# Two wide attentions of a decoder stack: per-head score matmuls in row tiles instead of masked keys

## The edit

`softmax_attention` and its two calls go; a new function `wide_attention` does both. Its unit is the whole sequence: 16 score matmuls of 32 rows, four row tiles side by side, from unspread keys, into four banks that one sequence fills. The maximum comes in two halves (first call), or in one with a subtraction into SBUF and one exponential of all heads (second call). The sums are two adds on GpSimd, a reduction on VectorE. Keys and values are projected into the banks `turned[0]` and `turned[1]` that the turned probabilities use; q, the turned x and the turned inverse share `misc`.

```diff
-def softmax_attention(nc, d, keep, tag, head_dim, scale, *, cross=False, ...):
...
+def wide_attention(nc, d, keep, tag, scale, *, cross):
+    count, D, chunks = SEQS, 32, 4
+    keys, W, in_k = (CTX, 80, C) if cross else (S, S, E)
...
+        half, quarter = sb("half", [S, HEADS, W // 2]), sb("quarter", [S, HEADS, W // 4])
...
+        score = bank("score", [S, HEADS, S])
+        turned = [bank(f"turned{i}", [S, 4, S]) for i in range(2)]
+        out_b, misc = bank("out", [E, chunks, S]), bank("misc", [S, 4, S])
...
+        def pT_copied(eng, n, c):
+            eng.wait_ge(sem["pT_second" if c > 1 else "pT_first"], n * 2 + c % 2 + 1)
...
+            def halve(n, p):
+                pool.wait_ge(sem["probs_ready"], n + 1)
+                reach(pool, sem["quartered"], n)
+                pool.tensor_tensor(half[:], prob[p][:, :, 0:W // 2], prob[p][:, :, W // 2:W], ALU.add)\
+                    .then_inc(sem["halved"], 1)
+                pool.wait_ge(sem["halved"], n + 1)
+                reach(pool, sem["inv_step"], 2 * n)
+                pool.tensor_tensor(quarter[:], half[:, :, 0:W // 4], half[:, :, W // 4:W // 2], ALU.add)\
+                    .then_inc(sem["quartered"], 1)
...
+            def slot(n, p):
+                halve(n, p)
+                if cross and within(n, 3, count):
+                    stage_context(n + 3, 1 - p)
+                if within(n, -2, count):
+                    root(n - 2, p)
+                    store_sum(n - 2, p)
+                residual_base(n, p)
+                if within(n, 4, count):
...
+            def project_k(n, p):
+                if cross:
+                    pe.wait_ge(sem["kin_ready"], n + 1)
+                for c in range(chunks):
+                    mm = pe.matmul(turned[0][:, c, 0:keys], wk[:, c, :], kin[p][:], start=True, stop=True)
+                mm.then_inc(sem["k_ready"], 1)
+            def project_v(n, p):
+                pe.matmul(turned[1][0:keys].rearrange("p c s -> p (c s)"), kin[p][:], wv[:], start=True, stop=True)\
+                    .then_inc(sem["v_ready"], 1)
+            def scores(n, p):
+                pe.wait_ge(sem["q_copied"], n + 1)
+                pe.wait_ge(sem["k_copied"], n + 1)
+                reach(pe, sem["shifted" if cross else "probs_ready"], n)
+                for c in range(chunks):
+                    for j in range(4):
+                        mm = pe.matmul(score[:, 4 * j + c, 0:keys], qT[p][32 * j:32 * j + 32, c, :],
+                                       kT[p][32 * j:32 * j + 32, c, :], start=True, stop=True,
+                                       tile_position=(32 * j, 0), skip_group_check=True)
+                mm.then_inc(sem["scores_ready"], 1)
+            def turn_probs(n, p, c):
+                if c == 0:
+                    pe.wait_ge(sem["probs_ready"], n + 1)
+                if c > 1:
+                    pT_copied(pe, n, c - 2)
+                elif c == 0 and within(n, 2, count):
+                    pe.wait_ge(sem["k_copied"], n + 3)
+                elif c == 1 and within(n, 1, count):
+                    pe.wait_ge(sem["v_copied"], n + 2)
+                else:
+                    pT_copied(pe, n - 1, c + 2)
+                for j in range(4):
+                    mm = pe.transpose(turned[c % 2][0:keys, j, :], prob[p][:, 4 * j + c, 0:keys], ident[:])
+                mm.then_inc(sem["probs_turned"], 1)
+            def weigh(n, p, c):
+                pT_copied(pe, n, c)
+                if c == 0:
+                    pe.wait_ge(sem["v_copied"], n + 1)
+                    reach(pe, sem["r_ready"], n)
+                for j in range(4):
+                    mm = pe.matmul(out_b[32 * j:32 * j + 32, c, :], vd[p][:, 128 * c + 32 * j:128 * c + 32 * j + 32],
+                                   pT[c % 2][:, j, :], start=True, stop=True,
+                                   tile_position=(0, 32 * j), skip_group_check=True)
+                mm.then_inc(sem["pv_done"], 1)
...
+            def out_product(n):
+                pe.wait_ge(sem["oT_ready"], n + 1)
+                for c in range(chunks):
+                    mm = pe.matmul(out_b[:, 0, :], oT[:, c, :], wo[:, c, :], start=(c == 0), stop=(c == chunks - 1))
+                mm.then_inc(sem["y_ready"], 1)
+            def slot(n, p):
+                if within(n, 1, count):
+                    scores(n + 1, 1 - p)
+                if within(n, 3, count):
+                    reach(pe, sem["invT_copied"], n)
+                    pe.wait_ge(sem["q_copied"], n + 3)
+                    turn_x(n + 3, 1 - p)
+                if within(n, -1, count):
+                    out_product(n - 1)
+                turn_probs(n, p, 0)
+                turn_probs(n, p, 1)
+                if within(n, 3, count):
+                    project_q(n + 3, 1 - p)
+                weigh(n, p, 0)
+                turn_probs(n, p, 2)
+                weigh(n, p, 1)
+                turn_probs(n, p, 3)
+                weigh(n, p, 2)
+                if within(n, 3, count):
+                    project_k(n + 3, 1 - p)
+                weigh(n, p, 3)
+                if within(n, 2, count):
+                    project_v(n + 2, p)
+                if within(n, 3, count):
+                    pe.wait_ge(sem["q_copied"], n + 4)
+                else:
...
+            def copy_xT(n, p):
+                act.wait_ge(sem["x_turned"], n + 1)
...
+            def copy_q(n, p):
+                act.wait_ge(sem["q_ready"], n + 1)
+                reach(act, sem["scores_ready"], n - 1)
+                act.activation(qT[p][:], misc[:], ACT.Copy, scale=scale).then_inc(sem["q_copied"], 1)
+            def copy_k(n, p):
+                act.wait_ge(sem["k_ready"], n + 1)
+                reach(act, sem["scores_ready"], n - 1)
+                act.activation(kT[p][:], turned[0][:, :, 0:keys], ACT.Copy).then_inc(sem["k_copied"], 1)
...
+            def exps(n, p):
+                reach(act, sem["probs_turned"], (n - 1) * 4)
+                reach(act, sem["halved"], n - 1)
+                if cross:
+                    act.wait_ge(sem["shifted"], n + 1)
+                    i = act.activation(prob[p][:, :, 0:keys], prob[p][:, :, 0:keys], ACT.Exp)
+                else:
+                    for h in range(HEADS):
+                        if h % 8 == 0:
+                            act.wait_ge(sem["max_ready"], 2 * n + h // 8 + 1)
+                        i = act.activation(prob[p][:, h, :], score[:, h, :], ACT.Exp, bias=negmax[p][:, h:h + 1])
+                i.then_inc(sem["probs_ready"], 1)
...
+            def slot(n, p):
+                if within(n, -1, count):
+                    copy_invT(n - 1)
+                if within(n, 2, count):
+                    copy_k(n + 2, p)
+                if within(n, 1, count):
+                    copy_v(n + 1, 1 - p)
+                if within(n, 3, count):
+                    copy_xT(n + 3, 1 - p)
+                if cross:
+                    copy_pT(n, p, 0)
+                    copy_pT(n, p, 1)
+                if within(n, 1, count):
+                    exps(n + 1, 1 - p)
+                if within(n, 3, count):
+                    copy_q(n + 3, 1 - p)
...
+            def maxima(n, p):
+                dve.wait_ge(sem["scores_ready"], n + 1)
+                reach(dve, sem["probs_ready"], n - 1)
+                if cross:
+                    dve.tensor_reduce(negmax[p][:], score[:, :, 0:keys], AX.X, ALU.max, negate=True)\
+                       .then_inc(sem["max_ready"], 1)
+                else:
+                    for h in (0, 8):
+                        dve.tensor_reduce(negmax[p][:, h:h + 8], score[:, h:h + 8, :], AX.X, ALU.max, negate=True)\
+                           .then_inc(sem["max_ready"], 1)
+            def shift(n, p):
+                dve.wait_ge(sem["max_ready"], n + 1)
+                reach(dve, sem["probs_turned"], (n - 1) * 4)
+                reach(dve, sem["halved"], n - 1)
+                dve.tensor_tensor(prob[p][:, :, 0:keys], score[:, :, 0:keys], copy_bcast(negmax[p][:], keys), ALU.add)\
+                   .then_inc(sem["shifted"], 1)
+            def copy_pT(n, p, c):
+                dve.wait_ge(sem["probs_turned"], n * 4 + c + 1)
+                reach(dve, sem["pv_done"], n * 4 + c - 1)
+                if cross:
+                    i = dve.tensor_copy(pT[c % 2][:], turned[c % 2][0:keys])
+                else:
+                    i = dve.tensor_tensor(pT[c % 2][:], turned[c % 2][:],
+                                          future[:].unsqueeze(1).broadcast_to([S, 4, S]), ALU.mult)
+                i.then_inc(sem["pT_second" if c > 1 else "pT_first"], 1)
+            def inverse(n, p):
+                dve.wait_ge(sem["quartered"], n + 1)
+                dve.tensor_reduce(sums[:], quarter[:], AX.X, ALU.add).then_inc(sem["inv_step"], 1)
+                dve.wait_ge(sem["inv_step"], 2 * n + 1)
+                reach(dve, sem["inv_ready"], n)
```

(32 more changed lines are left out.)

716 lines of the change are left out of this document (186 added, 530 removed).

## The program it belongs to

```python
def _mha(x, y, ..., causal):
    xn, yn = _ln(x, lnx_g, lnx_b), _ln(y, lny_g, lny_b)
    q = jnp.einsum('bsc,hcd->bhsd', xn, wq)
    k = jnp.einsum('btc,hcd->bhtd', yn, wk)
    v = jnp.einsum('btc,hcd->bhtd', yn, wv)
    a = jax.nn.softmax(jnp.einsum('bhsd,bhtd->bhst', q, k) * D ** (-0.5), axis=-1)
    if causal:
        a = a * (jnp.arange(t)[None, :] > jnp.arange(s)[:, None])
    o = jnp.einsum('bhst,bhtd->bhsd', a, v).transpose(0, 2, 1, 3).reshape(...)
    x_out = x + o @ li1_w + li1_b
    ...
```

## The kernel as it stood

| what | value |
|---|---|
| median of 3 runs | 7514.87 us (7513.99 to 7515.98) |
| the profiled execution, its span | 7514.85 us, 7513.1 us |
| PE, DVE, ACT, POOL busy, share of the span | 85%, 68%, 57%, 43% |
| mean granted TensorE clock | 0.924 |
| first wide attention, scores from / norms of the last sequence by | about 2898 us / 3645 us |
| second wide attention, about | 3965 us to 4662 us |
| L1573, maximum over 8 heads, 128x1024 (stage l1_attn, l2_attn) | 1219 ns |
| L1207, half-sums on POOL, 128x1024 (the same stages) | 2357 ns |
| L505 ACTIVATE and its ACTIVATION_READ_ACCUMULATOR (both wide attentions) | 353 ns and 213 ns, x2048 each |

### One profiled run, no edit

How to read it: one execution, slowest core, us unless ns; L and a number is a source line. 1 busy time by engine, 2 the same in 40 slices (tenths; PEclk the granted TensorE clock), 3 DMA queues, 4 the chain that set the end, 5 groups by cost and what they waited for, 6 DMA issues and landing times. The chain is left out here.

```text
span 7513.1 us, 170949 instructions
## 1 busy us (share of the span) xinstructions
PE 6377.0 (85%) x48948; PEld 4068.7 (54%) x49235; DVE 5105.6 (68%) x12163; ACT 4268.8 (57%) x14948; POOL 3222.2 (43%) x3945
## 2 busy tenths in 40 slices
PE   6998888887958865999919999899878888988995
PEld 5665555676845533666616666555434444444663
DVE  4885677541147777777366666677558888887787
ACT  3772666533546644777516776322247787777662
POOL 3663677427548874222242222300123333332666
PEclk7999999668979987999959999999999999999996
DMA  1003000003420000000000000000000000000000
GB/s 32 3 3 61 0 0 0 5 28 95 141 64 0 0 1 7 0 0 0 4 8 5 0 0 4 13 0 0 12 10 0 0 0 0 0 0 2 3 3 24
DMA packets 126863, 99.40 MB, mean 13 GB/s; under 512 B 35209, under 2 KB 107149, under 8 KB 126177
## 3 DMA queue, kind: packets, MB, share of 16 engines
q1 hardware_dynamic: 117601, 80.39, 4.3%
q0 software_dynamic: 9088, 16.88, 0.6%
HBM read 65.86 MB, written 33.18 MB: 13 GB/s over the span
## 5 line engine op out<-in xcount | busy, mean ns | idle before, releaser
L3792 ACT ACTIVATE l_attn_prob<-l_attn_score,l_attn_negmax 128x128 f32<-128x128 f32 x2048 | 731.0, 383 | 150.4 <-DVE l_attn_negmax L3919 150.2
L505 ACT ACTIVATE l2x_a_prob<-l2x_a_score,l2x_a_negmax 128x128 f32<-128x128 f32 (+1 forms) x2048 | 681.4, 353 | 80.3 <-DVE l2x_a_negmax L623 80.1
L3672 PE MATMUL l_attn_score<-l_attn_kd,l_attn_qk 128*128 128x512 f32 x1024 | 525.1, 595 | 0.0
L3792 ACT ACTIVATION_READ_ACCUMULATOR l_attn_prob<-l_attn_score,l_attn_negmax 128x1 f32 x2048 | 454.1, 222 | 0.0
L1483 ACT ACTIVATE l_attn_pT<-l_attn_turned 128x512 f32<-128x512 f32 x448 | 255.3, 626 | 342.7 <-PE l_attn_turned L1334 342.7
L348 PE MATMUL l2x_a_score<-l2x_a_kd,l2x_a_qT 128*128 128x512 f32 (+1 forms) x1024 | 439.2, 511 | 0.0
L505 ACT ACTIVATION_READ_ACCUMULATOR l2x_a_prob<-l2x_a_score,l2x_a_negmax 128x1 f32 x2048 | 436.6, 213 | 0.0
L3919 DVE TENSOR_REDUCE l_attn_negmax<-l_attn_score 128x4 f32<-128x512 f32 x512 | 350.2, 684 | 123.4 <-ACT l_attn_prob L3792 99.0
L3684 PE MATMUL l_attn_turned<-keep_ident,l_attn_prob 128*128 128x128 f32 x2048 | 335.9, 287 | 106.0 <-ACT l_attn_prob L3792 105.8
L977 ACT ACTIVATE l_xattn_pT<-l_xattn_turned 77x512 f32<-77x512 f32 x512 | 290.0, 591 | 177.0 <-PE l_xattn_turned L878 177.0
L1573 DVE TENSOR_REDUCE l_attn_negmax<-l_attn_score 128x8 f32<-128x1024 f32 x256 | 301.5, 1219 | 129.7 <-PE l_attn_score L1309 73.5
(11 more groups left out here) (551 smaller groups left out, 18432.6 us busy)
## 6 DMA issues: line engine op xcount, KB each, us to landing
l_moe_we<-in_l_moe_wu SPq DMA_DIRECT2D x78, 256.0 KB, 2.8
moe_rows<-keep_blank SPq DMA_DIRECT2D x1, 10062.0 KB, 60.3
l_moe_rows<-moe_rows SPq DMA_DIRECT2D x78, 129.0 KB, 2.8
l_moe_xT<-moe_back SPq DMA_DIRECT2D x32, 256.0 KB, 3.3
out<-keep_x SPq DMA_DIRECT2D x1, 4096.0 KB, 15.9
moe_back<-l_moe_xT,l_moe_rows POOLq DMA_INDIRECT x156, 2.9
l_xattn_kin<-in_ctxT SPq DMA_DIRECT2D x128, 19.2 KB, 1.9
l_moe_wd<-in_l_moe_wd SPq DMA_DIRECT2D x1, 2304.0 KB, 8.9
```

The lines of the kernel that those rows point to most:

```text
L505: e = act.activation(prob[c % 2][:, j, :], logits[:, j, 0:keys], ACT.Exp, bias=negmax[c % 2][:, j:j + 1], accum_out=sums[p][:, head:head + 1])
L3672: pe.matmul(score[b][:], qk[p][:, 0, :], kd[:, c, :, :], start=True, stop=False, skip_group_check=True)
L3792: i = act.activation(prob[b][:, j, :], score[b][:, j, :], ACT.Exp, bias=negmax[b][:, j:j + 1], accum_out=sums[p][:, b, 4 * j + c:4 * j + c ...
```

## On the chip

The kernel now needs 1.4% less time.

| what | before | changed |
|---|---|---|
| median (range), 4 runs each | 7515.42 us (7513.99 to 7518.73) | 7413.07 us (7402.59 to 7437.96) |
| ratio, 95% interval | | 0.9858 (0.9842 to 0.9874) |
| the profiled execution, its span | 7514.85 us, 7513.1 us | 7402.59 us, 7400.8 us |
| PE, DVE, ACT, POOL busy, share of the span | 85%, 68%, 57%, 43% | 84%, 68%, 54%, 46% |
| period of a sequence, first / second attention | 11.67 / 10.87 us | 10.39 / 9.99 us |

The change is faster by 1.4%, about half of the 205 us that were forecast; 7413 lies above the range. The period of a sequence is the time from one scaling of the attention's output to the next on VectorE; it is the mean of two neighbours, since even and odd sequences of the changed kernel differ by 0.18 us.

The account below looks back on a forecast made before the run. TensorE was taken to bound both wide attentions; periods near 9.8 and 9.6 us save 64 x (1.9 + 1.25) = 200 us, giving a forecast of 7310 us, range 7215 to 7400.

Parts of the forecast that it names:

- What bounds the kernel: Both wide attentions: TensorE sets the pace, busy 197.1 and 197.5 of 200 us; no other engine passes 158.
- What the scores give: Score matmuls: TensorE spared 2.3 us per sequence in the first attention, 1 us (about 2.1 to 1.1) in the second.
- The sum: Both attentions' time saved: 64 x (1.9 + 1.25) = 200 us less, from 1.9 us per first, 1.25 per second sequence.
- The new waits: First attention: some 0.4 us of new waits; second: old waits between units go about as new ones come.
- the half-sums: Work of 2.4 us and more, moved to a GpSimd that was busy 54 of 200 us.
- The way to the other side: Both attentions: serial chain through in-order queues runs to 12 us per sequence, about 7600 us; chance of slower 0.03.

Follow-up runs that it names:

- the last experiment: Changed kernel with GpSimd's add held, residual before subtraction, first attention's second half of maxima behind two copies, norm behind the last copy: 7347.48 us (7345.73 to 7367.64).

## Review

### Why the prediction was right in direction and half the size

**The main cause.** The time fell because the score matmuls of 32 rows, four row tiles at once, hold TensorE about a third as long. With the row tiles undone and all else of the rewrite kept, the kernel took 7594.57 us in one run, 73 us more than the kernel before on the same chip. By the periods (the time from one sequence to the next) the tiles are worth 2.23 us a sequence in the first attention and 0.70 in the second: 64 x 2.93 = 188 us. The rest of the rewrite gave back about 75 of them, in new waits and at the stages' ends, and most of that the forecast had not counted.

**What bounds the kernel, right.** The prediction said that TensorE sets the pace in both attentions. Before, it was busy 197 of 200 us in both.

**What the scores give, right for TensorE in both, for the period in the first only.** The prediction said that TensorE is spared 2.3 us a sequence in the first attention and 1 us in the second. Between the run without the tiles and the changed kernel its scores went from 3.43 to 1.10 us and from 2.08 to 1.06 us, as forecast. The second was scaled by columns for the old form alone; that sixteen matmuls with 77 columns take hardly less than with 128 was foreseen. But the period gained 2.23 and only 0.70 us. In the second attention the rows show one place where the difference goes: without the tiles the output product starts 0.11 us behind the turning of x, with them 0.47 to 0.66 us behind it, when VectorE's scaling is done. The sum went further and took 1.25 us for the second attention, though it let old and new waits cancel there: no row of it gives the 0.25. What the rest of the rewrite gave there is 0.18 us.

**The new waits, the step that failed.** The prediction allowed "some 0.4 us of new waits in the first attention", in the second none on balance, and came to periods "near 9.8 and 9.6 us". They are 10.39 and 9.99. In the first attention the rest of the rewrite costs 0.95 us a sequence. More than half of that is one collision that the prediction did not see, although it named the half-sums that move to GpSimd: it counted them as work for an idle engine. GpSimd's add of 2.36 us runs just when VectorE copies the inverse sums, the copy takes 1.40 us instead of 0.43, and TensorE waits. With the add held back until the copy was done, and nothing else changed, the copy took 0.43 us, the period fell to 9.87 us and the kernel to 7374.96 us. The Trainium skill states the rule on the page "SBUF — State Buffer", section "Who interferes with whom": a copy on VectorE can take the pair of ports that it shares with GpSimd, whoever starts first holds it for the whole instruction, and the other "fully blocks". The trace agrees in the main: the copy that started inside the add ended 0.28 us behind it, and where it started with no add running it took 0.43. As 0.28 is less than 0.43, a part of the copy's time did not wait for the add's end.

The other waits that were found come from VectorE's order. Its list puts the next sequence's maxima, 2.3 us, or 2.9 us with the subtraction, ahead of what TensorE needs now. With the residual taken ahead of the subtraction alone the second period fell by 0.26 us (7388.18 us). With this, the held add, the second half of the maxima put off and the norm behind the last copy, the periods were 9.72 and 9.73 us and the kernel took 7347.48 us. So the forecast periods were nearly within reach, and most of what lay between were waits in other engines' lists. Of the 0.95 us in the first attention the collision explains 0.52 and the last edits 0.15; the remaining 0.28 no run took apart.

**Filling and draining, left out of the sum.** The forecast took 64 periods. 64 x 1.28 = 82 us and 64 x 0.88 = 56 us would be saved, but the stages got shorter by 69 and 44: 25 us went at their ends. Some 15 of them are the draining: in the old kernel the last two sequences of the first attention took 9.15 and 5.61 us; in the new one the last five take 10.0 to 10.8 us each, close to a full period, and the second attention shows the like. About 7 are the filling: the first scaling comes 28.6 instead of 26.1 us behind the first copy of x, and in the second attention 41.2 instead of 36.2 us behind the last context copy. The last 2 are one period too many, as 64 sequences have 63 distances. That the cause is the whole-sequence chain, which is as long when it runs alone, is argued and was not tested.

**The account.** Against the 202 us of the forecast's sum, 64 x 0.62 = 40 us are missing in the first attention's period (1.28 us saved instead of 1.9), 64 x 0.37 = 24 in the second's (0.88 instead of 1.25) and 25 at the ends, which leaves 113; the profiled executions differ by 112. Told by cause: tiles -188; the rest of the rewrite +61 (0.95 x 64) in the first attention and -12 (0.18 x 64) in the second; the ends +25; together -114. These terms are differences of the same periods and stretches, so that they add up is no test of them. The run without the tiles is one: its profiled execution is 192 us longer than the changed kernel's, against the 188.

**The way to the other side.** The prediction's way to end slower was a serial chain of scores, maxima, exponentials, copy of q, turned inverse and scaling of 12 us a sequence. The periods are 10.39 and 9.99 us, so this did not happen. The waits that were found are links of that chain and of VectorE's list; that the chain as a whole sets the period no run shows.

### What to carry to other kernels

Before work is moved to an idle GpSimd, look at which VectorE operations will run at that moment: here an add that costs nothing by GpSimd's own load tripled a VectorE copy on the path (0.43 to 1.40 us), and one more wait, in the right place, made the kernel faster. When TensorE's work shrinks inside a fixed order, go through every in-order list and ask what each operation now waits for, and count the pipeline's ends beside its period. To see what a rewrite is worth, put its one expensive idea back alone: here the idea earned some 190 us and its surroundings cost about 75.

### What the runs showed of the hardware

The sixteen matmuls of 32 rows are 32 records, each about 0.27 us long, within 1.17 us, while the 8 records of the output product, of four matmuls of 128 rows with as many columns each, take 1.16 us: the row tiles run side by side. The Trainium skill says so on the page "TensorEngine Tiling (Array Packing)", section "Key Properties": different tiles can load weights and multiply in parallel. The trace agrees. The gain over four matmuls of 128 rows and 512 columns is less than fourfold: 1.10 us against 3.43 us, a factor of 3.1.

In the old kernel a collision the other way round shows in the rows, though no run took it apart: GpSimd's copy of x took 0.79 us. It began just behind a VectorE multiplication of two operands:

```profile
3208.40 0.68 DVE L600 TENSOR_TENSOR l2x_a_kd<-l2x_a_kT,l2x_a_kmask 128x512 f32<-128x512 f32 x1
3208.44 0.79 POOL L233 COPY l2x_a_xin<-l2x_z 128x128 f32 x1
```

In the changed kernel, which has no such multiplication, the same copy is short (duration in ns, min/median/max):

```profile
L1109 POOL COPY l2x_a_xin<-l2x_z x128: 279/287/300, 2891.3 to 4499.9; 128x128 f32 x116, 128x128 f32<-128x128 f32 x12
```

The executions scatter more than the kernel before did at first, and one profile shows where: in the last experiment's, 20 us above that kernel's other runs, the first copy of x in the first attention began at 2910.9 us instead of 2891.3. Its stretch from 200 to 780 us, which the change doesn't touch, had a mean granted clock of 0.93 of 2.4 GHz, against 0.97 in the changed kernel's profile. What lowered it no run shows.
